# Twelve products in two pieces of six, and stacked rows six partitions apart

### Which function is being tuned?

```python
# x: (4, 512, 512); Wq: (512, 512); Wk, Wv: (128, 512)
q, k, v = heads(x @ Wq.T), heads(x @ Wk.T), heads(x @ Wv.T)     # 32, 8 and 8 heads of 16
q, k = rope(q), rope(k)
logits = where(causal, q @ k.T * 16 ** -0.5, lowest)             # k, v repeated for 4 heads each
x = layernorm(x + (softmax(logits) @ v) @ Wo.T)
W = base + mean(abs(w - base)) * sign(w - base)                  # for w1, w2, w3
x = layernorm(x + (silu(x @ W1.T) * (x @ W3.T)) @ W2.T)
```

### Which lines change?

The six blocks of a stack no longer lie one after the other: row r of block n goes to partition 6 r + n instead of 16 n + r, for `Qs` and `Ks` alike, with the same bytes and the same number of DMAs. In a step that holds both a projection and an out projection, the projection's slices move from behind units 3, 5, 7 and 9 to 3 (two slices) and 7 (two slices), and those of the out projection from 5, 7 and 10 (two) to 5 (two) and 10 (two). Such steps are steps 4, 5 and 6 of the two middle sections.

```diff
--- before.py
+++ after.py
@@ -66,8 +66,9 @@
 
 V_TILE, K_TILE = 5, 4
 PROJECT = {0: (V_TILE, "cur"), 1: (2, "cur"), 2: (3, "cur"), 4: (0, "nxt"), 5: (K_TILE, "nxt"), 6: (1, "nxt")}
-PROJECT_AT = (3, 5, 7, 9)
+PROJECT_AT = {3: (0,), 5: (1,), 7: (2,), 9: (3,)}
 OUT_AT = {5: (0,), 7: (1,), 10: (2, 3)}
+PROJECT_BOTH, OUT_BOTH = {3: (0, 1), 7: (2, 3)}, {5: (0, 1), 10: (2, 3)}
 OUT_LAST = {2: (0, 1), 4: (2, 3)}
 PV_LATE, PV_EARLY = 1, 10
 O_COPY, O_HIGH, R_HIGH, R_MID = 6, 7, 3, 7
@@ -409,7 +410,7 @@
                         for n in range(6):
                             if Q_PARTS[n] == part:
                                 src = first_parts(r) if isinstance(r, int) and r < len(FIRST) else parts
-                                sp.dma_start(Qs[HD * n:HD * (n + 1), 8 * i:8 * i + 8, :],
+                                sp.dma_start(Qs[n:ROWS:6, 8 * i:8 * i + 8, :],
                                              src[:, part, :]).then_inc(q_in[i][part], 16)
 
                     def keep_k(r, part, done):
@@ -421,7 +422,7 @@
                             hold(sp, k_kept[part], b * 16, passed)
                         h = slice(4 * half, 4 * half + 4)
                         for n in range(6):
-                            sp.dma_start(Ks[HD * n:HD * (n + 1), h, :], k_dram[K_PARTS[n], :, h, :]).then_inc(k_in[half], 16)
+                            sp.dma_start(Ks[n:ROWS:6, h, :], k_dram[K_PARTS[n], :, h, :]).then_inc(k_in[half], 16)
 
                     def stacks(tile, b, r, part):
                         done = (hi_out, mid_out, lo_out)[part]
@@ -430,7 +431,7 @@
                             sp.wait_ge(done, 1)
                             for n in range(6):
                                 if K_PARTS[n] == part:
-                                    sp.dma_start(Ks[HD * n:HD * (n + 1), :, :], parts[:, part, :]).then_inc(k_in[0], 16)
+                                    sp.dma_start(Ks[n:ROWS:6, :, :], parts[:, part, :]).then_inc(k_in[0], 16)
                         elif tile == K_TILE:
                             keep_k(r, part, done)
                             if part == 2:
@@ -797,7 +798,7 @@
                                 act.wait_ge(done, n + 1)
                                 for m in range(6):
                                     if Q_PARTS[m] == part:
-                                        act.dma_start(Qs[HD * m:HD * (m + 1), 0:8, :], first_parts(n)[:, part, :]
+                                        act.dma_start(Qs[m:ROWS:6, 0:8, :], first_parts(n)[:, part, :]
                                                       ).then_inc(q_in[0][part], 16)
                     sections(Run(act, section))
                     pair(0, True, False)
@@ -1294,9 +1295,10 @@
                                     pass2(g2, n)
                                 if n == PV_LATE and g3:
                                     pv(g3, 1)
-                                if n in PROJECT_AT and up:
+                                both = up and sec.use("out", st)
+                                for k in (PROJECT_BOTH if both else PROJECT_AT).get(n, ()) if up else ():
                                     tile, who = PROJECT[st]
-                                    project(b + (who == "nxt"), tile, up, PROJECT_AT.index(n))
+                                    project(b + (who == "nxt"), tile, up, k)
                                 if not sec.cur and (st, n) in TURN_X1:
                                     m = TURN_X1[st, n]
                                     if m == 0:
@@ -1319,7 +1321,7 @@
                                     v_use = sec.use("project", 0)[0]
                                     turn(TURN[st], sec.use("turn", st), v_use)
                                 if out_use:
-                                    for k in (OUT_LAST if st == NKV - 1 else OUT_AT).get(n, ()):
+                                    for k in (OUT_LAST if st == NKV - 1 else OUT_BOTH if both else OUT_AT).get(n, ()):
                                         project_out(b - 1, st - OUT_STEP, out_use, k)
                                 if n == (MAX_TURN_LAST if st == NKV - 1 else MAX_TURN) and sec.use("max", st):
                                     max_transpose(sec.behind(st, 1), sec.use("max", st))
```

### What does the profiler show before the change?

The page is one execution under the profiler, slowest core; times in us unless marked ns, Lnnn a source line. Parts: engine busy times, 40 slices in busy tenths (PEclk is TensorE's granted clock), DMA queues, the critical chain, the costliest instruction groups (busy, mean ns, idle before and its releaser), DMA issues.

```text
span 938.5 us, 15625 instructions
## 1 busy us (share of the span) xinstructions
PE 872.2 (93%) x5186; PEld 615.5 (66%) x5186; DVE 704.9 (75%) x1875; ACT 339.4 (36%) x669; POOL 275.7 (29%) x338
## 2 busy tenths in 40 slices
PE   4489989999999999998999999999999999999993
PEld 3245445555545555555787888888888888888882
DVE  7688758777786778768489777787778778777876
ACT  3147656656675566647221011111111111111114
POOL 2355645745385534222331101101110110110012
PEclk9689999999999999999999999999999999999997
DMA  6955785656585444501302101110110111020004
GB/s 208 144 131 155 182 169 148 170 126 167 164 186 133 131 97 127 131 21 31 127 32 68 68 1 68 67 62 5 67 67 3 64 67 67 0 67 1 0 1 179
DMA packets 47004, 86.90 MB, mean 93 GB/s; under 512 B 12832, under 2 KB 27168, under 8 KB 45920
## 3 DMA queue, kind: packets, MB, share of 16 engines
q1 hardware_dynamic: 38400, 60.19, 24.4%
q10 hardware_dynamic: 8544, 25.96, 10.1%
HBM read 62.26 MB, written 5.64 MB: 72 GB/s over the span
## 4 chain that ended last, share of the span: by engine, by line
PE 75%; DVE 14%; issue 3%; DMA 3%; POOL 2%; ACT 2%; SPq 1%; ACTq 0%; DVEq 0%; POOLq 0%
PE PS L1121 19%; PE PS L1123 18%; PE PS L1122 18%; PE PS L1232 6%; PE PS L1260 6%; DVE masked L950 6%; PE PS L1249 5%; PE PS L1251 2%; DMA Oc<-Oe 1%; DVE rp L942 1%; DMA Qs<-masked 1%; DVE y L848 1%; ACT y L659 1%; DVE bnst L976 1%; DVE y L971 1%
## 5 line engine op out<-in xcount | busy, mean ns | idle before, releaser
L950 DVE CUSTOM_DVE_ANT_0 masked<-PS,mkw 128x384 bf16<-128x384 f32 (+3 forms) x512 | 225.4, 484 | 83.1 <-PE PS L1232 82.1
L701 ACT ACTIVATE Pt<-PS 128x512 f32<-128x512 f32 (+1 forms) x352 | 187.8, 559 | 131.8 <-PE PS L1251 130.8
L1121 PE MATMUL PS<-XH,WH 128*128 128x512 f32 x448 | 175.0, 391 | 1.7 <-DVE XL L909 1.5
L1123 PE MATMUL PS<-XH,WL 128*128 128x512 f32 x448 | 174.4, 389 | 0.0
L1122 PE MATMUL PS<-XL,WH 128*128 128x512 f32 x448 | 174.3, 389 | 0.0
L653 ACT ACTIVATE sg<-PS 128x512 f32<-128x512 f32 x56 | 33.6, 600 | 366.4 <-PE PS L1123 366.3
L1232 PE MATMUL PS<-Ks,Qs 96*128 96x384 bf16 (+3 forms) x512 | 131.4, 311 | 33.8 <-DVE negM L950 18.2
L534 POOL TENSOR_TENSOR Wr<-Wr 128x512 f32<-128x512 f32 x42 | 54.1, 1315 | 307.2 <-DMA Wr<-wall 307.2
L1249 PE MATMUL PS<-Qs,Ks 99*128 99x256 bf16 (+3 forms) x512 | 138.0, 303 | 4.2 <-ACT Pt L701 3.3
L848 DVE TENSOR_TENSOR y<-PS,y 128x512 f32<-128x512 f32 x224 | 139.3, 680 | 0.0
L1232 PEld LDWEIGHTS PS<-Ks,Qs 96*128 96x128 bf16 x512 | 41.0, 99 | 105.4 <-DVE negM L950 57.0
(11 more groups left out here) (115 smaller groups left out, 1241.8 us busy)
## 6 DMA issues: line engine op xcount, KB each, us to landing
y<-wall ACTq DMA_DIRECT2D x42, 512.0 KB, 4.4
Wr<-wall SPq DMA_DIRECT2D x42, 512.0 KB, 4.9
Qs<-parts SPq DMA_DIRECT2D x90, 128.0 KB, 4.4
Oc<-Oe SPq DMA_DIRECT2D x128, 32.0 KB, 2.8
Inv<-inv_dram SPq DMA_DIRECT2D x16, 256.0 KB
xraw<-xt SPq DMA_DIRECT2D x14, 256.0 KB, 3.6
y<-x ACTq DMA_DIRECT2D x3, 1024.0 KB, 6.8
out<-y SPq DMA_DIRECT2D x3, 1024.0 KB, 3.9
```

The source lines that it names most:

```text
L701: act.activation(Pt[t][:, h:h + m, :], PS[:, BANKS_P2[(g[0] * NU + n) % 3], 0:m * w].rearrange("p (m w) -> p m w", m=m), ACT.Exp, scale=SC ...
L950: least = dve.tensor_tensor_reduce(masked[:, (g[0] * NU + n) % 2, i * w:(i + 1) * w], bank, mkw[:, S - w:S], -1.0, -MASKED, ALU.add, ALU.m ...
L1121: pe.matmul(dst, stH, moH, start=(k == 0), stop=False)
L1123: return pe.matmul(dst, stL, moH, start=False, stop=(k == n - 1))
```

### What were the times without the change?

| what | before |
|---|---|
| median of 3 runs | 936.33 us (936.04 to 943.12) |
| profiled execution's own time | 940.31 us |
| its span in the trace | 938.5 us |
| granted TensorE clock, mean | 0.976 of full speed |
| TensorE matmul busy | 872.2 us, 93% |
| VectorE busy | 704.9 us, 75% |
| ScalarE busy | 339.4 us, 36% |
| GpSimd busy | 275.7 us, 29% |
| the chain that ended last | PE 75%, DVE 14%, issue 3%, DMA 3% |

### What happened to the run time?

The edit saved 1.1% of the run time.

| what | before | after |
|---|---|---|
| median of 4 executions each | 937.38 us (936.04 to 943.12) | 928.06 us (927.02 to 929.01) |
| ratio, 95% interval | | 0.9889 (0.9845 to 0.9932) |
| profiled execution | 940.31 us | 929.01 us |
| its span | 938.5 us | 927.2 us |
| granted clock, mean | 0.976 | 0.979 |

The change makes the kernel faster by 1.1%, about 9.3 us in the medians (a ratio is worked out over all executions and is not the quotient of the two medians). No engine does less work: what went is waiting. Of the chain that ended last, DMA has fallen from 3% to 1%.

What follows compares the result with a forecast made beforehand. The prediction took slow stack copies holding TensorE to bound the start, and TensorE the six steps with both products. Sum: 936.3 - 3.5 - 0.5 = 932.3 us; range 928 to 936.8.

Steps and rivals of the forecast that it cites:

- nothing from later stacks: Stacks after the first: no gain, since no other TensorE wait for them is seen, only 0.8 us for a row of maxima.
- the cause named for the first term: Start of the kernel: copies writing 16 neighbouring partitions are slow for their bytes; rows six apart should lessen the write contention.
- the first term: Start, 22 to 34 us: 1.44 MB at 200 GB/s takes 7.2 us instead of 12; 3.5 us counted as gain.
- the second term: Six steps with both products, TensorE the limit: one entry less per step, 6 x 0.09, about 0.5 us.
- the cut: First query stack: 4.8 us less lowered to 3.5, because the last parts are ready only inside the stretch.
- The forecast way to a slower kernel: Step 4: TensorE waits for the split of input slices wanted two units earlier, stacks land no sooner: about 938 us; slower 0.02.

### Why the time fell by more than twice what was forecast

The forecast was 932.3 us, 4.0 below: 3.5 us from an earlier first query stack, 0.5 us from fewer entries into float32 products, nothing from later stacks. The kernel took 928.06 us, ratio 0.9889 (0.9845 to 0.9932), just inside the end of the forecast range, and 929.72 us, ratio 0.9901 (0.9874 to 0.9929), on another occasion. To more than 1% faster the forecast had given a chance of 0.06. The direction was right, and so was the cause named for the first term; of the second term the larger part was a wait that the forecast had left out. Both terms were too small.

**The main cause is the first batch's stacks.** With these alone interleaved, and nothing else of the change, the kernel took 934.68 us against 941.04, ratio 0.9941 (0.9920 to 0.9963): 6.4 us of the 8.7 to 9.3 by the medians, and by the ratios 0.6% of 1.0 to 1.1%: more than half of the whole either way. TensorE's wait for the first query stack fell from 14.2 to 8.0 us, and because both TensorE and VectorE begin their first step behind it, nearly all of that reached the end: VectorE's first maxima start at 28.51 us instead of 34.78. After the change VectorE no longer waits there, so a still earlier landing would probably have given little more; no run tried that. With the stacks of all other batches interleaved instead, the ratio was 0.9995 (0.9973 to 1.0018).

**The failed step: the first term, 3.5 us where 6.4 were measured.** The forecast took the 1.44 MB that moved from 22 to 34 us at a better rate, 200 GB/s, which made 4.8 us less, and cut that to 3.5 because the last parts are ready only inside the stretch. The rate was about right: the DMA engines moved 212 GB/s from 22 to 26 us, at a share of 0.77, where they had moved 118 at 1.16. The term fell short by 2.9 us, in two steps: 1.3 by the cut, 1.6 by the bytes. The cut was without ground. The last blocks were late since they stood behind slow earlier ones (4.6 us from issue to landing, 2.4 after the change), not since their parts came late. Their issues ended at nearly the same time in both kernels. ScalarE's timeline before, and then after (start us, us, what):

```profile
23.91 2.02 ACTq L800 DMA_DIRECT2D Qs<-masked  x3
```

```profile
23.62 2.01 ACTq L801 DMA_DIRECT2D Qs<-masked  x3
```

From issue to landing these three blocks took 8.2 us before and 2.8 us after. The 4.8 us were too few since not all of the 1.44 MB had to land first: after the change only about 1.05 MB moved from 22 us to the end of the wait at 27.8 (183 GB/s over 5.76 us). Blocks of the next query tile, issued from 28.1 us before the change, and weights, issued from 28.9, were counted though the first scores do not wait for them; and more had landed before 22 us. What had to be counted was the time from the last issue to its landing, 8.2 us, against the landing of an unhindered block.

**What the placement does.** The same packets and bytes move faster when the 16 rows of a block are not neighbouring partitions. Rows two apart gave all of it: 2.9 us for the last blocks, a first wait of 8.2 us, ratio 0.9922 (0.9897 to 0.9948), against 0.9914 (0.9884 to 0.9943) for rows six apart, without the pieces in both. Only the place written to differs, so the forecast was right that neighbouring rows slow the writes; what they contend for, no run shows. That a wider spread is better still, a theory formed after the result, was not borne out. The Trainium skill, page "SBUF — State Buffer", section on the DMA port swizzle, has the bandwidth depend on the ports that the partitions reach: by its table 16 neighbours reach 4 of 16, rows two apart 8, rows six apart 13 for the first block. The runs agree in so far as the blocks with 4 ports land late, 8.2 us against 2.9 and 2.8; they show no gain from 8 to 13, and no port itself.

**The pieces gave 1.9 us, not 0.5.** With the pieces as before, steps 3 to 7 of the second section took 57.53 us; with the pieces of six 56.57, and the third section saves the same. The forecast took TensorE as the limit in these steps and counted one entry less per step, at 480 ns instead of 394. What it left out was a wait: before, TensorE came out of a piece of three products and waited for VectorE to finish with a bank of scores. TensorE's timeline in step 4, before, and then after:

```profile
175.34 0.23 PE L1239 MATMUL PS<-idb,mp 128*128 128x128 bf16 x1
176.28 0.34 PE L1232 MATMUL PS<-Ks,Qs 96*128 96x384 bf16 x1 [0.71 <-DVE negM L950]
```

```profile
165.66 0.23 PE L1240 MATMUL PS<-idb,mp 128*128 128x128 bf16 x1
165.91 0.34 PE L1233 MATMUL PS<-Ks,Qs 96*128 96x384 bf16 x1
```

From the transpose to the next product of scores it was 0.94 us and is now 0.25: three more products ahead of that place, moved there from a later one, fill the time in which VectorE catches up. That is 0.69 us of a section's 0.96; the other 0.27 us are what the forecast had counted, three entries at 0.09. The pieces alone measured 0.9961 (0.9937 to 0.9986); that interval holds 1.9 us (0.998), but the run is disturbed by the stall that is told next.

**What looked like a third gain is mostly a stall that comes and goes.** The two profiles differ by 11.3 us, and 3.4 us of that lie where the first section passes into the second. There TensorE waits for exponentials that ScalarE makes late because the gather of an attention output is still under way. The wait was 3.30 us before and 1.40 after, and a half clock behind the long one cost another 1.5 us. But with the pieces alone, whose instructions up to there are those of the kernel before, this wait was absent; with the later stacks alone interleaved it was 3.3 us; with the whole change on another occasion 1.9 us. It varies between executions, as do the times of the kernel before: 934.90 to 943.34 us on one chip, the first with a mean granted clock of 0.981, the last with 0.973.

**The later stacks: forecast at nothing, not quite nothing in the traces, not settled in the times.** The forecast saw no wait of TensorE for them. But GpSimd has one, just ahead of the stall: it must not write the next split part before a query block has landed, VectorE then waits for GpSimd, and the maxima that TensorE waits for come late. The waits from 103 to 142 us before, and then those from 97 to 132 us after (total us, times, longest):

```profile
POOL parts L558 <- DMA Qs<-parts: 2.6, 1, 2.6
DVE rp L938 <- POOL parts L558: 2.0, 1, 2.0
```

```profile
DVE rp L939 <- POOL parts L559: 0.6, 1, 0.6
```

Between the last two transposes of the first batch's maxima, the step around this wait, TensorE took 12.54, 13.01 and 13.39 us in the three kernels whose later stacks keep neighbouring rows, and 11.55 or 11.56 in the five whose later stacks are interleaved: 1.0 to 1.8 us less. In the times this does not show by itself: with the later stacks alone interleaved the ratio was 0.9995 (0.9973 to 1.0018). With all stacks interleaved the kernel took 931.71 us against 934.68 with the first batch's alone, but the intervals overlap. Whether the earlier start makes the stall rarer was not settled either.

**The forecast way to a slower kernel** was that TensorE would wait for the third and fourth input slices, wanted earlier in step 4. By the edit it is the second and the fourth that are wanted two units earlier. No such wait shows after the change.

### What carries over to other kernels?

When a DMA writes a few rows into neighbouring partitions and the DMA engines are busy all the time at a low rate, give the rows another partition stride; two is enough here, and where the rows are only summed over, their order is free. Price it by the last transfer that something waits for, from its issue to its landing against that of an unhindered one, and expect little from the same transfers where nothing waits; look for that wait on every engine, since one of GpSimd's can reach TensorE through VectorE. Before a difference between two profiles is put down to a change, look whether the place stays the same in another kernel with the same instructions up to there: here 3.4 us of 11.3 lay at a stall that comes and goes.

### What did the runs show of the hardware?

Blocks of 16 rows with 8 pieces of 1 KB each, copied from one part of the on-chip memory to another, landed in a median of 4.4 us over the kernel with neighbouring partitions, 3.0 with a stride of two and 2.9 with a stride of six, with the same number of packets. Those are the query blocks; the key blocks of the later batches, 64 KB each out of DRAM, hardly changed (2.9, 2.8 and 2.7 us). At the start, where several run at once, the last ones took 8.2, 2.9 and 2.8 us.

A TensorE wait of 3.30 us was followed by a granted clock of 0.50 (1.2 GHz) for the next products, 3.21 us for sixteen of them instead of 1.71; a wait of 1.40 us was not. The length of the wait does not decide alone: behind a wait of 2.6 us, in the kernel with the stacks alone, the sixteen took 1.71 us, and behind one of 1.9 us, in the repeat of the whole change, 2.94 us.
